# Attention groups batch by batch, with the work between two layers placed as steps inside the other batch's attention groups

**Profiler page.** The page is one execution under the profiler, slowest core; times in us unless marked ns, Lnnn a source line. Parts: engine busy times, 40 slices in busy tenths (PEclk is TensorE's granted clock), DMA queues, the critical chain, the costliest instruction groups (busy, mean ns, idle before and its releaser), DMA issues.

```text
span 2213.7 us, 27708 instructions
## 1 busy us (share of the span) xinstructions
PE 2010.7 (91%) x9530; PEld 1265.5 (57%) x9530; DVE 1105.7 (50%) x2506; ACT 909.8 (41%) x2191; POOL 989.6 (45%) x823
## 2 busy tenths in 40 slices
PE   7799999999999999998669999999999998579994
PEld 5455555555565556565435555555555555568883
DVE  4643433333343434344666656556556665654445
ACT  2143443333443434344544445444454444323331
POOL 1244445453535353510273454534544340567772
PEclk9899999999999999999779999999999998899997
DMA  6000000000000000000000000000000002249896
GB/s 231 10 1 0 22 1 1 1 22 0 1 1 22 0 1 1 1 29 1 0 1 1 1 1 1 1 1 1 1 1 1 1 16 96 105 118 241 238 237 162
DMA packets 47409, 86.72 MB, mean 39 GB/s; under 512 B 7728, under 2 KB 34352, under 8 KB 46640
## 3 DMA queue, kind: packets, MB, share of 16 engines
q1 hardware_dynamic: 34992, 68.26, 9.2%
q0 software_dynamic: 12288, 16.79, 4.1%
HBM read 67.86 MB, written 17.17 MB: 38 GB/s over the span
## 4 chain that ended last, share of the span: by engine, by line
PE 77%; DVE 9%; POOL 4%; issue 4%; ACT 3%; DMA 2%; SPq 1%; DVEq 0%; POOLq 0%; ACTq 0%
PE sco L469 21%; PE ps L521 11%; PE ps L510 10%; PE ps L544 6%; PE ps L454 6%; PE ps L525 5%; PE sco L667 4%; PE ps L430 2%; PE ps L456 2%; PE sco L685 2%; PE ps L533 1%; PE ps L674 1%; PE ps L675 1%; DVE rtv L937 1%; POOL big L1237 1%
## 5 line engine op out<-in xcount | busy, mean ns | idle before, releaser
L1231 POOL TENSOR_TENSOR rtv<-big,att 128x512 f32<-128x512 f32 (+1 forms) x134 | 170.8, 1274 | 676.7 <-ACT big L747 667.9
L510 PEld LDWEIGHTS ps<-ident,big 128*128 128x128 f32 x2304 | 272.6, 141 | 190.3 <-issue 142.2
L741 ACT ACTIVATE big<-rtv,nmax 128x128 f32<-128x128 f32 (+7 forms) x256 | 198.1, 774 | 371.1 <-DVE nmax L937 371.0
L510 PE MATMUL ps<-ident,big 128*128 128x128 f32 x2304 | 327.1, 275 | 15.4 <-ACT big L741 10.6
L962 DVE COPY PTs<-ps 128x512 f32<-128x512 f32 x216 | 147.8, 684 | 359.4 <-PE ps L510 358.9
L469 PE MATMUL sco<-hT,big 128*128 128x512 f32 (+3 forms) x768 | 295.5, 505 | 11.8 <-issue 11.1
L521 PE MATMUL ps<-PTs,att 128*128 128x512 f32 x576 | 294.7, 593 | 0.0
L741 ACT ACTIVATE big<-Ss,nmax 128x128 f32<-128x128 f32 (+7 forms) x256 | 197.9, 773 | 185.6 <-DVE nmax L937 184.6
L937 DVE CUSTOM_DVE_ANT_0 rtv<-sco,rtv 128x128 f32<-128x128 f32 (+7 forms) x256 | 192.9, 753 | 95.5 <-PE sco L469 94.1
L937 DVE CUSTOM_DVE_ANT_0 Ss<-sco,rtv 128x128 f32<-128x128 f32 (+7 forms) x256 | 191.4, 748 | 64.6 <-PE sco L469 48.6
L469 PEld LDWEIGHTS sco<-hT,big 128*128 128x128 f32 x768 | 129.8, 192 | 129.9 <-issue 110.0
(11 more groups left out here) (201 smaller groups left out, 2893.5 us busy)
## 6 DMA issues: line engine op xcount, KB each, us to landing
att<-in_we SPq DMA_DIRECT2D x64, 496.0 KB, 4.2
routed_sum<-big SPq DMA_DIRECT2D x2, 2176.0 KB, 17.2
vbig<-routed_sum SPq DMA_DIRECT2D x8, 512.0 KB, 7.5
big<-in_wmod SPq DMA_DIRECT2D x2, 1536.0 KB, 8.4
att<-in_we SPq DMA_DIRECT2D x64, 48.0 KB, 4.9
att<-in_wq SPq DMA_DIRECT2D x4, 640.0 KB, 4.1
h_rows<-big SPq DMA_DIRECT2D x17, 128.0 KB, 1.7
X<-in_x SPq DMA_DIRECT2D x1, 2048.0 KB, 11.9
```

What stands on the lines that cost most here:

```text
L510: last_ = tr(ptp[c % 2][:, h * P:(h + 1) * P], Pr[:, i % 2, h, j * P:(j + 1) * P], ident[:])
L741: af(Pr[:, i % 2, j, 0:(i + 1) * P], Ss[c % 2][:, 0:(i + 1) * P], ACT.Exp, scale=-1.0, bias=nmax[:, c % 2:c % 2 + 1], accum_out=rsum[:, i ...
L1231: gp.tensor_tensor(r[lo:P, 0, :], q[lo:P], rope[lo:P, 0, w], ALU.mult).then_inc(s["ropem"], 1)
```

**Timings so far.**

| what | value |
|---|---|
| time before, median of 3 runs (lowest to highest) | 2219.57 us (2218.19 to 2220.59) |
| the profiled execution's own time | 2215.47 us |
| its span in the trace | 2213.7 us |
| TensorE busy / weight loads | 2010.7 us (91%) / 1265.5 us (57%) |
| VectorE, ScalarE, GpSimd busy | 1105.7 us (50%), 909.8 us (41%), 989.6 us (45%) |
| chain of waits, TensorE's share | 77% |
| mean granted TensorE clock | 0.966 |

**Reference program.**

```python
h = _layernorm(x) * (1 + ca) + sa
x = x + ga * _L0_attn_ref(h, ...)             # attention of layer 0
h = _layernorm(x) * (1 + cb) + sb             # from here ...
x = x + gb * _L0_ffn_ref(h, weight, scale)    # out = h @ weight * scale; tanh(|out|) / |out|; clip of the norm
...
h = _layernorm(x) * (1 + ca) + sa
qc  = rms_norm(h @ wq_down,  q_norm_w)
kvc = rms_norm(h @ wkv_down, kv_norm_w)
k_rope = apply_rope(h @ wk_rope)              # ... to here: the work between the layers, each row by itself
x = x + ga * attention(qc, kvc, k_rope) @ wo  # attention of layer 1
h = _layernorm(x) * (1 + cb) + sb
x = x + gb * (routed experts(h) + shared expert(h))
```

**Change tried.** The units of attention are now numbered 0 to 15 in a different order: layer 0 batch 0 (four groups), layer 0 batch 1, layer 1 batch 0, layer 1 batch 1. The work between the layers is cut in 35 steps for a batch. Batch 0's steps stand in units 4 to 7 (layer 0, batch 1) and batch 1's in units 8 to 11 (layer 1, batch 0), up to 11 in a unit, as a new kind of step X; they take row tiles in pairs and use the bank `mis`. The projections for layer 1's first unit stand in layer 0's last one. GpSimd does the gate and the key ropes in between two units. The zeroing of DRAM is sent near the start, and the first experts' weights are loaded in between the stores of rows. VectorE alone does the first five ropes of layer 0. Some small tables lie in other places. Layer 0's per-group weights and layer 1's query weights are fetched for each batch instead of once for both. On TensorE, each of R, O, P and X waits until the bank's last user before it has been read out.

```diff
+PLACES = (((1, 2), (2, 2), (2, 3), (5, 2), (5, 3), (6, 2), (6, 3), (7, 2), (TT, 2), (TT, 3)),
+          ((1, 1), (2, 2), (5, 2), (5, 3), (6, 2), (6, 3), (TT, 2), (TT, 3)))
+SIDE_PLACES = ((3, 2), (3, 3), (4, 2), (4, 3), (5, 0), (6, 0), (6, 1), (7, 0), (7, 1), (TT, 0), (TT, 1))
+NPROJ = (HG + 1, HG)
+HEADS = ([HG] + list(range(HG)), list(range(HG)))
+HALF = T // 2
+NG = 2 * B * G
+def norm_sides(ph):
+    return [("stats", ph, 0), ("first", ph, 0)] + [(k, ph, p) for p in range(TT // 2) for k in ("turn", "mul")]
+WHOLE = (norm_sides(0) + [("ffn_root", 0, 0), ("ffn_tanh", 0, 0), ("ffn_scale", 0, 0)]
+         + [("add", 0, p) for p in range(TT // 2)] + norm_sides(1)
+         + [("rms_sums", 1, 0), ("rms_root", 1, 0)] + [("rms_scale", 1, p) for p in range(2)]
+         + [("keys", 1, p) for p in range(TT // 2)])
+SIDES = [WHOLE[0:11], WHOLE[11:22], WHOLE[22:31], WHOLE[31:35]]
+def side_of(n):
+    return SIDES[n % G] if G <= n < 3 * G else []
...
+    np_, steps, turn, idx, side = NPROJ[layer], [], 0, 0, 0
+    todo = [(1, HEADS[layer][c], c) for c in range(AHEAD, np_)]
+    if following is not None:
+        nn = NPROJ[following]
+        todo += [(0, m, np_ + k) for k, m in enumerate(HEADS[following])]
+        todo += [(1, HEADS[following][k], np_ + nn + k) for k in range(AHEAD)]
...
+            if (i, h) in PLACES[layer] and idx < len(todo):
+                steps.append(("P",) + todo[idx])
                 idx += 1
+            if (i, h) in SIDE_PLACES and side < sides:
+                steps.append(("X", 0, 0, side))
+                side += 1
...
+BASE = [sum(2 * NPROJ[k // (B * G)] for k in range(n)) for n in range(NG + 1)]
+STEPS = [attention_steps(n // (B * G), None if n == NG - 1 else (n + 1) // (B * G), len(side_of(n))) for n in range(NG)]
+ACT_STEPS, DVE_STEPS = ([copies_first(steps, odd) for steps in STEPS] for odd in (0, 1))
...
+            sp.wait_ge(s_zero, 1)
+            sp.dma_start(hd[B * T:B * T + P, :], zeros).then_inc(s_pad, 16)
+            for u in range(2):
+                sp.dma_start(accd[u].rearrange("(t p) m -> p t m", p=P), zeros.unsqueeze(1).to_broadcast([P, NT + 1, M])).then_inc(s_pad, 16)
+            for n in range(1, B * G):
+                sp.wait_ge(s["proj"], BASE[n])
+                sp.dma_start(WQ, a["wq"][n % G]).then_inc(s["wq"], 16)
+                sp.wait_ge(s["wos"], n)
+                sp.dma_start(WOr, a["wo0"][n % G]).then_inc(s_wo, 16)
...
-            sp.wait_ge(AT[1]["xadd"], B * G * TT + 1)
-            sp.dma_start(sw2, a["sw2"]).then_inc(s_sw2, 16)
-            for u in range(RING):
-                sp.dma_start(ring[:, u, :], a["we"][u]).then_inc(s_ew[u], 16)
-                sp.dma_start(ring2[0:I2, u, :], a["we2"][u]).then_inc(s_ew[u], 16)
-            sp.wait_ge(s_zero, 1)
-            sp.dma_start(hd[B * T:B * T + P, :], zero).then_inc(s_pad, 16)
-            for u in range(2):
-                sp.dma_start(accd[u].rearrange("(t p) m -> p t m", p=P), zero.unsqueeze(1).to_broadcast([P, NT + 1, M])).then_inc(s_pad, 16)
-            with sp.Fori(0, NT // 2) as it:
-                for u in range(2):
-                    sp.wait_ge(s_hrow, it * 2 + (u + 3))
-                    sp.dma_start(hd[bass.ds((it * 2 + u) * P, P), :], hrow[:, u, :]).then_inc(s_hst[u], 16)
...
+            for t in range(NT):
+                sp.wait_ge(s_hrow, t + 3)
+                sp.dma_start(hd[t * P:(t + 1) * P, :], hrow[:, t % 2, :]).then_inc(s_hst[t % 2], 16)
+                if t < RING:
+                    sp.dma_start(ring[:, t, :], a["we"][t]).then_inc(s_ew[t], 16)
+                    sp.dma_start(ring2[0:I2, t, :], a["we2"][t]).then_inc(s_ew[t], 16)
+                if t == RING:
+                    sp.dma_start(sw2, a["sw2"]).then_inc(s_sw2, 16)
...
+                def side(kind, ph, p, b):
+                    q = (b * 2 + ph) * (TT // 2) + p
+                    t = b * TT + 2 * p
+                    if kind == "turn":
+                        pe.wait_ge(s_nx, q + 1)
+                        for a_ in range(2):
+                            for k in range(KT):
+                                last = tr(sides[:, a_, k, :], xs[:, a_, k * P:(k + 1) * P], ident[:])
+                        last.then_inc(s_nt, 1)
+                    elif kind == "mul":
+                        W, N = (Wff, M) if ph == 0 else (Wdown, RAW)
+                        pe.wait_ge(s_nh, q + 1)
+                        for a_ in range(2):
+                            for k in range(KT):
+                                last = mm(mis[:, a_ * M:a_ * M + N], hs[:, a_, k, :], W[:, k, :], start=(k == 0), stop=(k == KT - 1))
+                        last.then_inc(s_nm, 1)
+                    else:
+                        pe.wait_ge(s_qk1, t + 2)
+                        pe.wait_ge(s_v1, 5 * b + 5)
+                        for a_ in range(2):
+                            tr(mis[0:QR, a_ * M:a_ * M + P], raw[:, t + a_, 0:QR], ident[:])
+                            last = tr(mis[:, a_ * M + P:(a_ + 1) * M], krows[:, t + a_, :], ident[:])
+                        last.then_inc(s_qk1t, 1)
...
+                        if kind == "X":
+                            what, ph, p = side_of(n)[c]
+                            if what not in ("turn", "mul", "keys"):
+                                continue
+                            mark, batch = {"turn": "Xh", "mul": "Xu", "keys": "Xc"}[what], (n // G - 1) % 2
+                        if kind in "ROPX":
...
...
+                        if kind == "X":
+                            if n == G and c < 4:
+                                pe.wait_ge(s_sw, 16 * 7)
+                            side(what, ph, p, batch)
+                            user = (mark, batch * (TT // 2) + p + 1 if what == "keys" else (batch * 2 + ph) * (TT // 2) + p + 1)
+                        elif kind == "P":
+                            if c == np_:
+                                if L2 == 0:
+                                    pe.wait_ge(s["wq"], (n + 1) * 16 + 16)
                                 else:
-                                    pe.wait_ge(s["wqs"], g + 2)
...
...
-            attention(0)
-            pe.wait_ge(s_sw, 16 * 6)
-            for ph, W, N in (("B", Wff, M), ("C", Wdown, RAW)):
-                layer_norm_products(ph, W, N)
...
-            attention(1)
+            attention()
...
+                def squares(ph, p, b):
+                    t = b * TT + 2 * p
+                    act.wait_ge(s_nu, (b * 2 + ph) * (TT // 2) + p + 1)
+                    for t in (t, t + 1):
+                        if ph == 0:
+                            af(vbig[:, t, M:2 * M], ffo[:, t, :], ACT.Square, accum_out=t16[:, 5, t:t + 1]).then_inc(s_fss, 1)
+                        else:
+                            af(vbig[:, t, RAW:RAW + QR], raw[:, t, 0:QR], ACT.Square, accum_out=t16[:, 5, t:t + 1])
+                            af(vbig[:, t, RAW + QR:RAW + QR + KVR], raw[:, t, QR:QR + KVR], ACT.Square,
+                               accum_out=t16[:, 6, t:t + 1]).then_inc(s_rss, 1)
+                def side(kind, ph, p, b):
+                    q = (b * 2 + ph) * (TT // 2) + p
+                    own = slice(b * TT, (b + 1) * TT)
+                    if kind == "stats":
+                        act.wait_ge(s_var, b * 2 + ph + 1)
+                        af(t16[:, 4, own], t16[:, 3, own], ACT.Sqrt).then_inc(s_std, 1)
+                    elif kind == "turn":
+                        act.wait_ge(s_nt, q + 1)
+                        act.wait_ge(s_nm, q)
+                        shift, scale = ((3, 4), (0, 1))[ph]
+                        for k in range(KT):
+                            last = af(hs[:, :, k, :], sides[:, :, k, :], ACT.Identity,
+                                      bias=modT[:, ph, 2 * shift + k, b:b + 1], scale=modT[:, ph, 2 * scale + k, b:b + 1])
+                        last.then_inc(s_nh, 1)
+                        if p:
+                            squares(ph, p - 1, b)
+                    elif kind == "ffn_root":
+                        squares(0, TT // 2 - 1, b)
+                        act.wait_ge(s_fss, (b + 1) * TT)
+                        af(t16[:, 6, own], t16[:, 5, own], ACT.Sqrt).then_inc(s_ffv, 1)
+                    elif kind == "ffn_tanh":
+                        act.wait_ge(s_ffv, b * 2 + 2)
+                        af(t16[:, 8, own], t16[:, 7, own], ACT.Tanh).then_inc(s_fft, 1)
+                    elif kind == "rms_sums":
+                        squares(1, TT // 2 - 1, b)
+                    elif kind == "rms_root":
+                        act.wait_ge(s_rms, b + 1)
+                        af(t16[:, 7:9, own], t16[:, 5:7, own], ACT.Sqrt).then_inc(s_rmsd, 1)
+                    elif kind == "keys":
+                        t = b * TT + 2 * p
+                        act.wait_ge(s_qk1t, b * (TT // 2) + p + 1)
...
...
+                def pair_normalised(q, t):
+                    v.wait_ge(s_nt, q)
+                    for a_ in range(2):
```

(134 more changed lines are left out.)

375 lines of the change are left out of this document (148 added, 227 removed).

**Outcome.** Faster: a run takes 1.0% less time than it did.

The changed kernel took 2196.61 us (median of 4 runs, 2195.76 to 2198.82) against 2219.58 us: a ratio of 0.9898, 95% interval 0.9881 to 0.9916, about 23 us faster. The prediction was 2162 us, with a range of 2136 to 2188 us; the gain came out less than half as large. The profiled execution has a span of 2193.9 us; TensorE is busy for 2005.1 us of it, VectorE for 1091.9, ScalarE for 912.2, GpSimd for 990.6, and the mean granted clock is 0.975.

What follows compares the result with a forecast made beforehand. TensorE was taken to bound both attentions, and a chain through VectorE, ScalarE and GpSimd the stretch between. Gains of 71, 12 and 4 us, together 87, less 30 given back: 2219.6 - 87 + 30, about 2162 us, between 2136 and 2188.

Steps and rivals of the forecast that it cites:

- The gain from taking the stretch between the layers out: Between the layers: 119.51 us at clock 0.74 go, 48 us of TensorE work remain, a gain of about 71 us.
- TensorE's own work at full clock: Work moved from between the layers: products with Wff about 14 us, with Wdown 12, transposes about 10.
- The stalls: Given back by side steps in the attention units: shared bank 16 us, table loads 12, GpSimd a few; 30 us taken.
- Table loads: ScalarE, between the exponentials: some 20 loads of 1.28 us, of which half may reach TensorE, 12 us.
- GpSimd: Gates and key ropes at four borders of units delay the value copy, a few us.
- The shared bank: 40 side steps on TensorE through the bank of R, O and P, perhaps 0.4 us of stall each, 16 us.
- VectorE and ScalarE have room for the moved work: Layer 1's attention units: busy for only 395.03 and 321.13 of 660 us, so both can take it.
- The clock: Work between the layers ran at granted clock 0.74; moved into the attention units it was to run at full clock.
- The smaller gains: Router's stage about 12 us and first ropes about 4 us, beside the gain between the layers.
- The router's stage: TensorE's 12.3 us wait for a row, behind a store queued after weights and zeroing, goes: about 12 us.
- The first ropes: Start of layer 0: without GpSimd beside VectorE they may save about 4 us.
- The sum: Whole kernel: gains of 87 us less 30 us given back, from 2219.6 to about 2162 us.

Runs made afterwards that it cites:

- six edited kernels: Changed kernel with side steps out, gate moved, no table loads, VectorE's adds and scalings out, copy ahead of maximum, or the last four together: 2102.16 to 2192.94 us.

**Why the forecast held in direction and missed in size.**

The main cause of the small gain: the side steps (the work between the layers, cut in 35 steps for a batch) stall TensorE for 61 us where 30 us were allowed for, and 49 of these 61 us lie in layer 1's attention units. With all side steps left out the kernel took 2102.16 us; with them it took 2196.61 us. The largest part that runs show is side work in the in-order queues of VectorE and GpSimd ahead of copies that TensorE waits for: taken out of the way together with the table loads, it gave 32 us back.

**The gain from taking the stretch between the layers out: right.** It was put at 119.5 us less about 12 us of layer 1's first work that stays, 107.5 us. Without side steps the attention part was shorter by 1742.2 - 1636.7 = 105.5 us. That the chain of waits there went through VectorE, ScalarE and GpSimd does not stand in the rows named for it, but the trace of the kernel before bears it out: about 27, 13 and 24 us of it, against 38 us of TensorE.

**TensorE's own work at full clock: right.** It was put at 36 us from durations at full clock. The delays that the side steps leave where nothing stalls add up to 37 us.

**The stalls: this is the step that failed.** The prediction took 0.4 us for each of 40 steps through the shared bank, 12 us for ScalarE's table loads and a few for GpSimd, 30 us in all. The 0.4 us had no row behind them. Measured: 98.0 us given back less 37 us of own work, 61 us. It also laid the weight on the wrong causes; VectorE's queue it put at nothing:

- Table loads: without any of them the attention units were shorter by 3.8 us, not 12.
- GpSimd: with its gate and key ropes behind the value copy instead of ahead of it the units were shorter by 13.4 us, and the kernel took 2185.06 us. The change puts 4.64 us of gating ahead of a copy that TensorE's first product with the values waits for.
- VectorE: with the adds and the RMS scalings left out the units were shorter by 12.7 us, and the kernel took 2181.36 us. They stand in bursts in front of the copy that empties the transposes' own bank of PSUM for the next ones. With the copy put ahead of the held row maximum again, which the side steps had undone, they were shorter by 5.1 us.
- The shared bank: 16 us were allowed for it. In the changed kernel's trace the waits for a side step to be read out of the bank, or of a side step for the bank, add up to 10.7 us, so this term was not what was missing:

```profile
PE ps L606 <- ACT hs L820: 2.2, 2, 1.1
PE ps L606 <- ACT hT L842: 1.5, 2, 0.7
PE ps L511 <- DVE vbig L1051: 1.5, 2, 1.2
```

- All four edits together (table loads, GpSimd, VectorE's work and its order) took 31.8 us off and the kernel took 2165.26 us. With the 10.7 us for the bank, some 18 us of the 61 us are put down to no cause.

**"VectorE and ScalarE have room for the moved work" was read from the wrong number.** Busy for 395 of 660 us (VectorE) is an average. Between an exponential and TensorE's next transposes stands one queue that does its work in order, and what a burst in it has beyond the slack of that one step TensorE pays: GpSimd's 4.64 us of gating made TensorE wait for 4.9 us at the start of a unit of layer 1, and under 0.1 us was lost at that of a unit of layer 0. Layer 1's units have less slack: in the kernel before VectorE is busy for 53.3 of 90.5 us in one of them, against 44.8 of 116.9 us in one of layer 0's, and its reciprocals take 1.75 us for each tile there against 0.17 us:

```profile
L1108 DVE RECIPROCAL rinvw<-rsum x64: 1734/1748/1753, 1070.9 to 1845.1; 128x256 f32<-128x256 f32 x64
```

The same steps stalled TensorE for 12 us in layer 0's units and for 49 us in layer 1's. That the reciprocal and the busier queue are the reason is argued from these rows; no run changed them alone.

**The clock.** Behind the stalls in layer 1's units the granted clock fell to half in six short stretches, 34 us in all, so their mean is 0.96; with GpSimd's part moved it was 0.98, with all four edits 1.00, with one stretch of 3.4 us left. In layer 0's units with side steps there was one of 3.4 us. At half speed TensorE loses at most half of such a stretch, 17 us, so this is part of the 49 us. The prediction took full clock for all of the moved work.

**The smaller gains.** The router's stage was to gain about 12 us from the store that no longer queues behind weights and zeroing: all behind the last unit got shorter by 11.5 us. In the six edited kernels, whose code there is the same, this part took 337.3 to 341.4 us against 337.1 us, so 7 to 11.5 us is what can be said. The first ropes were to save 4 us: the first tile was done 0.8 us earlier, and this point lay anywhere from 118.4 to 123.3 us in profiles of kernels with the same start, so nothing can be said.

**The sum.** The units gain 105.5 us and give 98.0 us back, the part behind them gains 11.5 us and the start 0.8 us: 19.8 us between the two profiled spans, 23 us between the medians. The prediction had 57 us; the stalls account for 31 of the 34 to 37 us between. The first ropes are 3 us short of their term, and the stretch between the layers 2 us.

Two sentences of the Trainium skill bear on this. SBUF — State Buffer, in "Who interferes with whom", says that a VectorE instruction with two SBUF inputs contends with a GpSimd instruction that reads SBUF, as one in a 2-port mode does with any, for a shared port pair that is an exclusive lock. The trace agrees: the two adds of the burst in unit 9 took 1.33 and 1.48 us against a median of 0.48 us, each ending 0.28 us behind an instruction of GpSimd. In unit 10 a VectorE instruction of 8 columns with one input took 0.94 us beside GpSimd and the next one 0.17 us; no row shows in which mode it ran. ScalarE: Activation LUTs, in "Table sets: the hidden batching unit", counts two table loads for an exponential followed by a square root and none more for a hyperbolic tangent. The trace agrees: 16 loads of 1.283 us for 8 roots, and none ahead of the tangent.

**What to carry to other kernels.**

Price work that is moved beside other work by the queue that it enters: for each step, what stands behind it in that queue, who waits for that, and how much slack the wait has; the engine's mean busy share did not show it here. Put side work behind what the critical engine waits for, in pieces no longer than the slack, and check that added steps don't undo an order on which the neighbours rest. If the same work can go into two stretches, try first the one whose helper engines are idler: here it cost 30 us in one and 68 us in the other, though no run moved it from one to the other.

**What the runs showed of the hardware that was not expected.**

- The length of attention units whose code is the same agreed to within some 0.3 us in all profiles (units 0 to 3: 457.20 to 457.22 us; units 12 to 15: 356.25 to 356.43 us) while whole times differ by several us, so borders of stages settle differences of 3 us that whole times can't.
- Single stalls of TensorE in an otherwise full stream were followed by stretches of 3.4 to 6.8 us at half the granted clock: six in layer 1's units with the change, behind waits of 4.9, 5.7, 2.0, 2.9, 6.0 and 4.6 us, and one with the four edits, where the longest wait was 3.3 us. In layer 0's units one of 3.4 us came behind a wait of 2.0 us.
